# First attention layer: a turn of the weight preparation behind the row of maxima instead of behind the stacking

## What was changed

A turn of the preparation is put into the list of events behind the token `row` where the step is one of the first layer, and stays behind the token `stack` in the second layer.

```diff
-                if token == "stack" and turn is not None and turn < len(prep) + 2:
-                    yield at[0], "stack", at[1], at[2], 0
+                if token == ("row" if layer is causal else "stack") and turn is not None and turn < len(prep) + 2:
+                    yield at[0], token, at[1], at[2], 0
                     yield None, "prep", 0, 0, turn
                     continue
```

## The program it belongs to

```python
# 1: causal attention          x: (16, 224, 512), ctx: (16, 750, 512)
scores = q @ k.T / sqrt(32); scores = where(causal, scores, -inf)
x = layernorm(x + lora_linear(softmax(scores) @ v, wo, ao, bo))
# 2: self attention, cross attention, relu feed-forward, each with a layer norm behind it
x = _ln(x + _mha(x, x, x)); x = _ln(x + _mha(x, ctx, ctx)); x = _ln(x + relu(x @ fc1_w + fc1_b) @ fc2_w + fc2_b)
# 3: feed-forward with ternary weights
x = layernorm(x + bitlinear(gelu(bitlinear(rmsnorm(x), w1, b1)), w2, b2))
# ternary weights: scale = 1 / mean(|w|); q = clip(round(w * scale), -1, 1)
```

## Baseline

| what | value |
|---|---|
| time before, median of 3 runs | 3278.21 us (3267.07 to 3283.9) |
| time of the profiled execution | 3278.91 us |
| span of the profiled execution | 3277.1 us |
| TensorE busy | 3004.1 us, 92% |
| VectorE busy | 2572.7 us, 79% |
| ScalarE busy | 2000.3 us, 61% |
| GpSimd busy | 1260.6 us, 38% |
| mean busy share of the DMA engines from 150 to 650 us (first layer) | 57.8% on the one queue that carries nearly all |
| rows of maxima sent from 150 to 650 us | 54 |

### Its profile

How to read it: one execution, slowest core, us unless ns; L and a number is a source line. 1 busy time by engine, 2 the same in 40 slices (tenths; PEclk the granted TensorE clock), 3 DMA queues, 4 the chain that set the end, 5 groups by cost and what they waited for, 6 DMA issues and landing times.

```text
span 3277.1 us, 87025 instructions
## 1 busy us (share of the span) xinstructions
PE 3004.1 (92%) x34642; PEld 2383.4 (73%) x34642; DVE 2572.7 (79%) x4750; ACT 2000.3 (61%) x4650; POOL 1260.6 (38%) x1139
## 2 busy tenths in 40 slices
PE   7998999998899869999999999999889999999996
PEld 4887888887889747777778778787766556565562
DVE  5776778888899858999999899999856666666666
ACT  2554555666778627777777777787754435444352
POOL 0454431136765743444443444443122223232222
PEclk9999999998999889999999999999999999999998
DMA  4566655446654645655655655564441221212212
GB/s 119 173 188 213 191 173 153 146 133 191 182 174 139 165 113 127 145 133 138 144 124 135 137 133 144 133 141 101 138 151 33 49 55 46 54 44 52 56 39 48
DMA packets 447330, 405.86 MB, mean 124 GB/s; under 512 B 272496, under 2 KB 354544, under 8 KB 445776
## 3 DMA queue, kind: packets, MB, share of 16 engines
q1 hardware_dynamic: 446672, 400.04, 46.0%
q10 hardware_dynamic: 256, 0.26, 0.0%
HBM read 239.98 MB, written 109.52 MB: 107 GB/s over the span
## 4 chain that ended last, share of the span: by engine, by line
PE 46%; DVE 18%; DMA 15%; ACT 8%; SPq 5%; issue 5%; POOL 3%; ACTq 0%; POOLq 0%; DVEq 0%
PE at_ps L768 19%; PE at_ps L1429 4%; PE at_ps L854 4%; DVE at_mx_cross L987 3%; DVE at_p L996 3%; PE at_ps L910 3%; PE at_ps L1443 3%; PE at_ps L1454 3%; PE at_ps L889 3%; DMA self_spill<-at_proj 2%; PE at_ps L1410 2%; DMA causal_spill<-at_proj 2%; ACT at_ps L944 2%; DMA at_stacks<-at_mrow 2%; DMA at_o_raw<-at_values 2%
## 5 line engine op out<-in xcount | busy, mean ns | idle before, releaser
L996 DVE TENSOR_TENSOR at_p<-at_ps,at_p 125x448 f16<-125x448 f32 (+2 forms) x1280 | 750.7, 596 | 146.7 <-ACT at_ps L944 137.3
L943 ACT ACTIVATE at_p<-at_ps 125x448 f16<-125x448 f32 (+2 forms) x1280 | 678.5, 530 | 302.8 <-PE at_ps L889 191.0
L944 ACT ACTIVATE at_ps<-at_ps 125x448 f32<-125x448 f32 (+2 forms) x1280 | 680.5, 532 | 0.0
L987 DVE TENSOR_REDUCE at_mx_cross<-at_ps 128x1 f32<-128x750 f32 x512 | 477.0, 932 | 29.6 <-PE at_ps L854 27.3
L1069 POOL TENSOR_TENSOR at_o_sum<-at_o_raw 128x256 f32<-128x256 f32 x192 | 121.4, 632 | 878.3 <-ACT at_o_raw L950 878.0
L910 PE MATMUL at_ps<-at_values,at_p 112*128 112x65 f16 (+3 forms) x6656 | 304.7, 186 | 22.8 <-DVE at_p L996 10.5
L1477 ACT ACTIVATE at_masks<-at_ps,at_b_cols 128x256 f32<-128x256 f32 x224 | 107.0, 478 | 337.4 <-PE at_ps L1410 337.4
L991 DVE TENSOR_REDUCE at_mx<-at_ps 112x2 f32<-112x448 f32 (+1 forms) x512 | 304.0, 610 | 9.5 <-PE at_ps L864 7.4
L1410 PE MATMUL at_ps<-at_xt,at_early 128*128 128x256 f16 x1792 | 302.3, 276 | 8.3 <-ACT at_w_first L1478 5.5
L910 PEld LDWEIGHTS at_ps<-at_values,at_p 112*128 112x128 f16 (+1 forms) x6656 | 268.4, 97 | 48.3 <-DVE at_p L996 19.3
L1429 PE MATMUL at_ps<-at_w_second,at_w_first 128*128 128x512 f16 x896 | 283.6, 379 | 0.0
(11 more groups left out here) (200 smaller groups left out, 6887.3 us busy)
## 6 DMA issues: line engine op xcount, KB each, us to landing
at_x_res<-x SPq DMA_DIRECT2D x124, 256.0 KB, 3.0
cross_spill<-at_proj SPq DMA_DIRECT2D x64, 487.0 KB, 3.2
at_x_rows<-x SPq DMA_DIRECT2D x92, 256.0 KB, 3.3
at_prep<-bit SPq DMA_DIRECT2D x32, 512.0 KB, 4.5
at_early<-ctx SPq DMA_DIRECT2D x32, 512.0 KB, 5.2
at_stacks<-cross_spill SPq DMA_DIRECT2D x64, 243.5 KB, 3.7
causal_spill<-at_proj SPq DMA_DIRECT2D x64, 224.0 KB, 2.9
at_stacks<-causal_spill SPq DMA_DIRECT2D x128, 112.0 KB, 2.2
```

The costliest lines, as they stand in the source:

```text
L943: act.activation(mem.p_hi[0:self.KC, n % 4, 0:self.P_COLS], scores, ACT.Exp, scale=EXP_SCALE)
L944: act.activation(scores, scores, ACT.Exp, scale=EXP_SCALE).then_inc(self.exp_done, 1)
L987: dve.tensor_reduce(self.mx[:, at, t, h:h + 1], mem.ps_qk[:, :, 0:self.KT // 2], AX.XY, ALU.max).then_inc(self.max_done, 1)
L996: dve.tensor_tensor(mem.p_lo[0:self.KC, n % 4, cols], mem.ps_st[0:self.KC, self.st_bank(b, g, n), cols], mem.p_hi[0:self.KC, n % 4, cols], ...
```

## Forecast, written ahead of the run

TensorE was taken to set the first layer's pace. Of 27.4 us of row waits some 8 stay; about 19 us over 13.5 sequences make 22 over 16, 13 expected: 3278 - 13 = 3265 us, between 3247 and 3284 us.

## On the chip

New time over old: 0.9952, so close to no change.

The changed kernel takes 3263.45 us, the median of 13 runs (3254.12 to 3270.92), against 3278.21 us of 13 runs of the kernel before (3267.07 to 3291.55). The ratio is 0.9952, with a 95% interval of 0.9935 to 0.9968: faster by 0.48%.

What follows compares the result with a forecast made beforehand.

Steps and rivals of the forecast that it cites:

- TensorE sets the pace and waits for the row, 27.4 us between 150 and 650 us: First layer: TensorE sets the pace; a group's first scores wait for its row of maxima to land, 27.4 us in all.
- The row lands 3 us or more sooner: Step 2, first layer: leaving ahead of its turn and behind a quicker spill, the row should land 3 us or more sooner.
- Some 8 us of the wait belong to the second layer's weights and stay: Row issued at 315.06 us took 10.08 us behind the second layer's weights; some 8 us of wait stay.
- The later spill and stacking of steps 0 and 1 cost nothing: First layer: the turn ahead of the spill delays stacking by 2 to 3 us; needed two steps later, so no cost.
- VectorE's sums keep their place or have slack: First layer: VectorE's 16 sums, touched by the change, keep their place among their neighbours or have slack.
- The sum, 13 us of some 22: Whole kernel: 22 us of row waits over 16 sequences, 13 us expected back since part turns into other waits; 3265 us.

## Afterwards

### Why the prediction was right, and where it was not

**The main cause.** The change makes the kernel faster, 3278.21 to 3263.45 us, ratio 0.9952 (0.9935 to 0.9968), because the row of maxima of step 2 no longer leaves behind the preparation's turn of the same step, with its load of 512 KB and two stores of 256 KB. TensorE's first scores of a group had waited for that row, 1.6 to 3.7 us in eight of the first ten sequences. With the turns that have such stores moved alone (the first 29 of the layer's 48), the kernel had a ratio of 0.9966 (0.9946 to 0.9987), and up to 430 us the waits for rows fell from 29.0 us to the 8.4 us of a single one, which stands behind the second layer's weights. With only the later turns moved the ratio was 0.9996 (0.9977 to 1.0015) and 24.8 us of them stayed. With only step 2's turn moved they fell to 4.4 us, at a ratio of 0.9960 (0.9941 to 0.9979).

**TensorE sets the pace and waits for the row, 27.4 us between 150 and 650 us: right.** Over the whole layer the wait was 31.6 us and became 7.0 us, 24.6 us less.

**The row lands 3 us or more sooner, because its own turn follows it and because step 2's spill is quicker: the first part right, the second of little weight.** The turn's three issues cost 1.46 us ahead of the row. The row then took 3.0 to 4.4 us to land in the ten sequences before the change, and 1.6 us, with its turn behind it, in the one place where it can be read after it: some 4 us sooner in all. The spill of step 2 is quicker too, 2.5 us instead of 5.1 us on average. But with step 1's turn moved alone, which leaves that spill at 2.8 us, 26.8 us of row waits stayed up to 430 us, and with those of steps 0 and 1 moved 24.9 us, of 29.0 us before. A kernel that moved only the later turns, and so had the old order up to 430 us, had 24.8 us, so no effect of the quicker spill can be told from the noise. The row issued at 342.75 us before the change landed at 346.96 us, about when the turn's two stores did (346.6 and 347.2 us). The Trainium skill (DMA: Bandwidth & Descriptors, Queues, rings and completion order) says of each DMA engine that descriptors are consumed in ring order, and that a later one may finish its write before an earlier one. The row's 4.2 us behind the turn and its 1.6 us ahead of one agree.

**Some 8 us of the wait belong to the second layer's weights and stay: right in kind.** The wait was 5.5 us before and 6.4 us after, so 8 us was some 2 us large; in the eight kernels traced it ran from 4.4 to 8.7 us.

**The later spill and stacking of steps 0 and 1 cost nothing, as the stacking is needed two steps later: wrong.** The maxima now wait 14.6 us in 13 places for a stacking, by which six tenths of the 24.6 us were given back. 10.1 us of it, in 8 places, are for a stacking of step 0, whose spill took 4.9 us on average behind its own turn instead of 2.0 us. The slack of two steps that the prediction counted on was not enough for these 3 us. With step 0's turn left behind its stacking and the other two moved, no wait for step 0 was left. For step 1, whose spill also has its turn ahead now, the maxima did not wait. The other 4.5 us are for step 3, which has no turn of its own; with step 2's turn moved alone all of the 10.2 us of stacking waits were for it. Step 2's turn stood ahead of that spill before the change too, but TensorE now comes on without its wait for the row, so the spill follows the turn more closely and the maxima follow the spill more closely. That this is the reason is inferred from those times, not tested by a run. With only the turns of steps 0 and 1 moved, where TensorE still stood still 24.9 us for rows, no stacking was waited for, although step 0's spill was as slow (4.5 us): the slack ran out only once the row waits were gone.

**VectorE's sums keep their place or have slack: wrong, though it did no harm here.** They moved with their turns. In the part with the sums a sequence took 35.36 us before and 35.0 us after, which is 2 to 2.5 us for the layer. Other placements show what it can do: 33.9 us with only steps 0 and 1 moved, 36.5 us with only step 2 moved, and some 40 us with steps 1 and 2 moved, where VectorE stood still 22.3 us in 5 places for a load that had just been issued. It can be worth as much as the row: the kernel with only steps 0 and 1 moved kept 24.9 us of row waits and was faster than before by a ratio of 0.9957 (0.9943 to 0.9972) all the same.

**The sum, 13 us of some 22: right in size (14.8 us), in part by luck.** Two errors of opposite sign nearly cancel. The prediction took 9 of the 22 us off for other waits, without saying which, and 14.6 us were given back, 5.6 us more. What makes up for it is a term that the prediction did not have: the same 7326 matmuls took 543.7 us instead of 550.7 us, at a mean granted clock of 0.98 instead of 0.96. Behind the 2.6 us wait that ended at 258.2 us before the change, TensorE ran from 258 to 261 us at a granted clock of 0.50, 1.2 GHz:

```profile
258.00:261.00 3.00, 2.80 (x26) 0.50 0.44 167
261.00:264.00 3.00, 3.00 (x48) 0.97 0.42 106
...
147.00:150.00 3.00, 3.00 (x55) 1.00 0.48 177
418.00:421.00 3.00, 3.00 (x36) 0.53 0.41 155
```

(length, busy, matmuls, granted clock, DMA share, GB/s; 26 matmuls in the first stretch and 48 in the next; the last two lines are named below). So a wait for the row could cost more than its own length. The shorter waits that took its place mostly did not: behind the 1.2 us wait that ended at 225.1 us after the change the granted clock was 1.00. It was 0.57 behind one of 2.1 us. The length of the wait alone does not decide it: before the change the clock was 1.00 behind a wait of 1.9 us (147 to 150 us) and 0.53 behind one of 1.6 us (418 to 421 us). The Trainium skill (TensorE: Matmul & The Clock Gate, What's actually happening) says that the gate follows how busy TensorE has been recently, with 1.2 and 2.4 GHz as its two states. The stretches at 0.50 and at 1.00 agree. Put together for the layer: 24.6 - 14.6 + 1.0 of waits and 7.0 of clock give 18.0 us, and 18.1 were measured. The 1.5 us that the first scores came later and 1.1 us in the later layers leave 15.5 us between the two spans.

**What stays open.** The small loss ahead of the first scores and behind the layer is within what single executions differ by: the later layers, unchanged in all kernels, took from 2600.8 to 2616.3 us in them. Of the 33.9 us that a sequence takes with steps 0 and 1 moved, only that TensorE's waits vanish in it is shown, not which of the sums' new neighbours does it. Up to 430 us the kernel with only the turns of steps 1 and 2 moved was the quickest (4563 matmuls issued, against 4437 with the whole change), behind that the one with only those of steps 0 and 1. A kernel with the first order for the pieces with stores and the second for the sums was not tried.

### What to carry to other kernels

When bulk background traffic is issued from the same engine as small transfers that somebody waits for, put the bulk behind the small one, and then look at what stands behind the bulk next: here a spill took over part of the wait (14.6 us for the 24.6 us saved). A background turn that is spread over several engines moves in the order of all of them, so check the distance between a load and its reader on each: two turns put next to each other cost more (40.3 us a sequence against 35.4, some 25 us over five sequences) than the whole change brings (14.8 us). Count for a wait of TensorE also the slow clock that can follow it.

### What the runs showed of the hardware

- A wait of 2.6 us on TensorE was followed by half clock, 0.50 from 258 to 261 us; behind one of 1.2 us the granted clock was still 1.00. Between these, waits of 1.6 to 2.1 us were followed by either. In the first layer the matmuls took 7.0 us less with fewer such stretches, next to 11.0 us less of waiting.
- The row itself is 1.8 KB. It took 1.6 us to land with its turn behind it, 4.2 us behind a turn's megabyte, and 10 us behind the second layer's 3 MB of weights: what stood ahead of it set its time to landing.
- Step 0's spill of 224 KB took 2.0 us on average up to 430 us when the last turn's load lay some 14 us back, and 4.9 us when it lay 1.5 us back.
- The unchanged layers behind the first took 2600.8 to 2616.3 us in eight profiled executions, a spread as large as the gain under study. A stretch bounded by the same instruction on both sides was the usable measure in the traces.
